# Expert steps that begin on the first token tiles' slots: an early table, blank rows made inside the loop, weights in pieces

**Profiler page.** One profiled execution on the slowest core, in us unless ns is written; L12 is line 12 of the kernel. 1 busy time (PEld: TensorE's weight loads), 2 busy tenths in 40 slices (PEclk: granted clock), 3 DMA queues, 4 the chain that ended last, 5 costly groups with the idle time before them and its releaser, 6 DMA issues.

```text
span 527.6 us, 8705 instructions
## 1 busy us (share of the span) xinstructions
PE 384.5 (73%) x1930; PEld 296.1 (56%) x1930; DVE 268.6 (51%) x977; ACT 235.4 (45%) x604; POOL 295.1 (56%) x435
## 2 busy tenths in 40 slices
PE   0678997958775787119999999999999999900000
PEld 0677855525443454018888888888888888700000
DVE  3888177996660436303666322222233332319997
ACT  0586743372543743204555555555555555500000
POOL 4624885888888884612556666666555556620000
PEclk9999998997996999758999999999999999965555
DMA  7941232224999989665545554455455545259996
GB/s 178 263 205 42 100 107 75 102 100 145 246 249 257 249 326 350 249 204 155 149 141 175 164 155 147 147 173 150 153 170 152 164 134 171 81 187 407 380 404 248
DMA packets 45734, 100.94 MB, mean 191 GB/s; under 512 B 8553, under 2 KB 26606, under 8 KB 44144
## 3 DMA queue, kind: packets, MB, share of 16 engines
q1 hardware_dynamic: 32672, 66.66, 40.6%
q0 software_dynamic: 12720, 33.64, 19.2%
q10 hardware_dynamic: 288, 0.03, 0.0%
HBM read 53.93 MB, written 47.55 MB: 192 GB/s over the span
## 4 chain that ended last, share of the span: by engine, by line
PE 47%; POOL 19%; DMA 11%; DVE 9%; issue 8%; ACT 3%; SPq 1%; POOLq 0%; DVEq 0%; ACTq 0%
PE two_banks L923 23%; POOL slots_dram L535 15%; PE two_banks L940 11%; DVE x_sb L1450 7%; DMA slots_dram<-loopb,slot_i 6%; PE two_banks L909 6%; DMA gu_w<-pairs_dram 3%; PE two_banks L929 3%; POOL pause L538 2%; PE two_banks L795 2%; POOL rstd L482 2%; DMA x_sb<-in_x 1%; ACT loopb L599 1%; PE two_banks L770 1%; DVE stats L1017 1%
## 5 line engine op out<-in xcount | busy, mean ns | idle before, releaser
L542 POOL DMA_INDIRECT pairs_dram<-routing,loopb x137 | 134.8, 984 | 103.5 <-issue 82.7
L535 POOL DMA_INDIRECT slots_dram<-loopb,slot_i x128 | 127.6, 997 | 51.4 <-issue 22.6
L923 PE MATMUL two_banks<-gu_w,routing 128*128 x548 | 142.9, 384 | 0.1
L1421 DVE TENSOR_TENSOR routing<-routing,two_banks 128x128 f32<-128x128 f32 x137 | 39.4, 287 | 160.5 <-ACT routing L687 147.7
L923 PEld LDWEIGHTS two_banks<-gu_w,routing 128*128 128x128 f32 x548 | 94.7, 193 | 7.9 <-issue 0.5
L682 ACT ACTIVATE routing<-two_banks 128x256 f32<-128x256 f32 x137 | 52.6, 384 | 85.9 <-PE two_banks L909 84.8
L940 PE MATMUL two_banks<-dn_w,routing 128*128 x274 | 81.8, 381 | 0.0
L909 PE MATMUL two_banks<-ident,loopb 128*128 128x128 f32 x274 | 53.2, 277 | 22.4 <-DMA loopb<-slots_dram 22.4
L770 PE MATMUL two_banks<-gu_w,sgu_w 128*128 128x512 f32 x128 | 62.9, 629 | 0.4 <-ACT loopb L610 0.4
L909 PEld LDWEIGHTS two_banks<-ident,loopb 128*128 128x128 f32 x274 | 39.0, 143 | 36.6 <-DMA loopb<-slots_dram 22.7
L1450 DVE SCALAR_TENSOR_TENSOR x_sb<-gu_w,wts,x_sb 128x256 f32<-128x256 f32 x128 | 51.0, 480 | 11.8 <-DMA gu_w<-pairs_dram 11.8
(11 more groups left out here) (234 smaller groups left out, 387.1 us busy)
## 6 DMA issues: line engine op xcount, KB each, us to landing
loopb<-slots_dram SPq DMA_DIRECT2D x137, 128.5 KB, 2.2
gu_w<-pairs_dram SPq DMA_DIRECT2D x32, 512.0 KB, 7.8
slots_dram<-gu_w SPq DMA_DIRECT2D x32, 257.0 KB, 15.4
gu_w<-in_gate_up SPq DMA_DIRECT2D x4, 2048.0 KB, 11.8
out<-x_sb SPq DMA_DIRECT2D x3, 1024.0 KB
dn_w<-in_down SPq DMA_DIRECT2D x1, 2304.0 KB, 15.9
pairs_dram<-routing,loopb POOLq DMA_INDIRECT x137, 2.6
x_sb<-in_x SPq DMA_DIRECT2D x2, 1024.0 KB, 13.4
```

The costliest lines, as they stand in the source:

```text
L535: pool.indirect_dma_start(out=slots_dram, out_offset=bass.IndirectOffsetOnAxis(ap=slot_i[:, at:at + 1], axis=0), in_=xg[:, r, 0:ROW], in_o ...
L542: pool.indirect_dma_start(out=pairs_dram, out_offset=bass.IndirectOffsetOnAxis(ap=xg[:, u % RING, D:ROW].bitcast(I32), axis=0), in_=yb[u % ...
L923: ins = pe.matmul(bank[2 + u % 2][:, 0:2 * I], xT[:, u % 2, c, :], w, start=(c == 0), stop=(c == KC - 1))
```

**Timings so far.**

| what | us |
|---|---|
| runs (3): median, lowest, highest | 532.5, 531.38, 534.62 |
| the profiled execution's own time | 529.38 |
| span of its trace | 527.6 |
| TensorE busy in the span | 384.5 (73%) |
| POOL busy in the span | 295.1 (56%) |
| DVE busy in the span | 268.6 (51%) |
| ACT busy in the span | 235.4 (45%) |

**Reference program.**

```python
x = x + attn(layernorm(x))            # 16 heads of 16, first 16 rows of each batch, 3 rounds
tokens = layernorm(x).reshape(-1, 256)
scores = sigmoid(tokens @ router_weight.T)            # 32 experts in 4 groups
topk_idx = 4 best of (scores + bias) within the 2 best groups
topk_w = 2.5 * scores[topk_idx] / sum(scores[topk_idx])
mixed = sum_k topk_w[k] * down_w[e_k] @ (silu(gate_w[e_k] @ t) * (up_w[e_k] @ t))
shared = shared_down @ (silu(shared_gate @ t) * (shared_up @ t))
x = x + mixed + shared
```

**Modification.**

1. **Early table.** `EARLY` = 32 expert tiles are taken from tiles 1 to 16 alone: the counts of the first two parts (a third product in `rank`, three small DVE operations in step 3) give each expert's full tiles, and `early_table` (step 12 on DVE, eleven small operations) the first 32 of them; PE turns it in front of its operation of step 12 (`turn_table(1)`), DVE keeps it in step 13. The loop's first 32 steps need no count of the rest.
2. **Late table.** The other steps' table is made behind tile 0's routing (`late_table`), turned by PE inside the loop behind the gate and up of step 5 (`turn_table(2)`, four products, as before), and kept by DVE there; PE then waits for it before it goes on to turn tile 7.
3. **The loop's first loads** wait for the scatters of their own ring slot only (`moved[u]`, u < 16): tile u = 0 for the first scatter of n = 28, u = 15 for the last of n = 31.
4. **Blank rows** are 128 rows behind the true counts, tile 0's among them, one row to a partition and descriptor. SP issues the 32 DMAs inside the loop, two behind each load from u = 16 to 31; the load of u = 32 waits for all of them. POOL's wait for them is gone.
5. **Weights.** Gate and up of experts 0 to 15 now wait for the slots of tiles 17 to 31 only, experts 16 to 25 for the tenth `up` and the tenth addition, 26 to 29 for the fourteenth `up` and the twelfth addition, the last two for the last `up`.
6. **Order.** `chosen` is cut into one more piece, `ROUTE_AT` spreads the routing of tiles 17 to 31 over steps 4 to 11 (4 to 9 before), and the last units of the attention are handed out a little earlier. `STAGE_AT` comes from a list of planned times of the steps: a stage is put where the scatters that it waits for should have landed. So `stage(27)` to `stage(30)` stand behind the attention and tile 0's scores, in front of the last six units that ACT takes part in; before, only `stage(30)` and `stage(31)` stood there, behind all units. The waits of ACT in the loop's step 0 for the additions are gone, since the places of the last four pairs' results are others.

```diff
-BLANK_ROWS = 2 * P
+EARLY = 32
+TABLE = 160
...
-UNITS_AT += [1, 1, 2, 2, 1, 2, 1]
+UNITS_AT += [1, 1, 2, 2, 0, 1, 1]
...
+TABLE_AT = 12
+TABLE_STEP = 5
...
+            sp.wait_ge(slots_ready, len(PARTS))
             for m in range(2):
...
+            sp.wait_ge(up_done, 10)
+            sp.wait_ge(pair_added, 10)
+            sp.dma_start(gu_w[:, 16:26], gate_up[:, 16:26]).then_inc(gu_in[1], 16)
...
-                if u >= RING:
+                if u < RING:
+                    sp.wait_ge(moved[u], 16 * len(range(u, TT * TOPK, RING)))
+                else:
...
             for u in range(FIXED):
+                if u == EARLY:
+                    sp.wait_ge(blanked, 16 * E)
+                    sp.wait_ge(tables_ready, 2)
                 load_tile(u)
+                if EARLY // 2 <= u < EARLY:
+                    for e in range(2 * u - EARLY, 2 * u - EARLY + 2):
+                        make_blank(e)
...
                 if t == 0:
-                    pool.wait_ge(blanked, 16 * E)
                     pool.wait_ge(slots_ready, len(PARTS) + 1)
...
-            units(BEFORE_LOGITS, len(UNITS))
             for n in STAGE_AT.get(("tail", 0), []):
                 stage(n)
+            units(BEFORE_LOGITS, BEFORE_LOGITS + 4)
             stage(TT - 1)
+            units(BEFORE_LOGITS + 4, len(UNITS))
...
+            def turn_table(nth):
+                pe.wait_ge(ecol_ready, nth)
+                for c in range(2 * nth):
+                    ins = pe.matmul(table_ps[:, c, :], ecol[:, c:c + 1], ident[:, :], start=True, stop=True)
+                ins.then_inc(table_turned, 1)
...
                 if step[0] in RANK_AT:
                     rank(RANK_AT[step[0]])
+                if step[0] == TABLE_AT + 1:
+                    turn_table(1)
...
             pe.wait_ge(tables_ready, 1)
+            pe.wait_ge(blanks_known, 1)
...
                     gate_up_of(u, eid(u))
+                    if u == TABLE_STEP:
+                        turn_table(2)
...
+                    if u == TABLE_STEP:
+                        pe.wait_ge(tables_ready, 2)
```

219 lines of the change are left out of this document (131 added, 88 removed).

**Forecast.** Two stretches were taken as limits, POOL's scatter, then PE's loop; loop start from 235.31 to 215.3 (-20.0), clock -1.2, late table +1.5, blanks +0.5 sum to -19.2 us: 532.5 to 513.3, range 502 to 525.

**Outcome.** New time over old: 0.9665, so faster.

The changed kernel takes **516.13 us** (median of 4 runs, 512.64 to 518.52), the kernel before 533.56 on the same chip (4 runs): ratio **0.9665**, 95% interval [0.9605, 0.9725]. The forecast was 513.3, with 502 to 525 as its range.

A forecast was written before the change was run, and what follows sets the result against it.

The forecast's parts named there:

- (c): Attention's third round: fewer waits for scatters on ACT, so logits at 164 and the attention's last product 6.2 us earlier.
- (a): Slots of tiles 17 to 31 on DVE: ready at 139.4, POOL stands 5.1 us and is 5.8 us late from there.
- (b): Early table in front of the second round's logits: DVE takes the logits at 144.0, 4.5 us late, bounds 0 and 7.
- (d): Behind the attention: scores at 193.5, four stages, wait for n = 26, 10.6 us of units; first tile turned at 215.3.
- (e): Other conditions of the first turn come earlier: n = 28 issued about 201.5, 9 us to land, tile there at 213.
- (f): Clock in the loop's first steps no longer low, since PE comes from the units: -1.2 us (0 to -1.6).
- (g): Late table at step 5 of the loop, four products and DVE's four copies: +1.5 us (0.5 to 4).
- (h): 32 blank DMAs inside the loop, for which the load of u = 32 waits: +0.5 us, bounds 0 and 13.
- The second: Rival: weights make scatters land late, stages n = 22 and 24 wait 4.5 us each; start about 224, 522 us; chance 0.15.
- The first: Rival: start still earlier, (a) and (b) at low ends and scatters landing in 2.7 us; start 204.5, 502.5 us; chance 0.15.
- The third: Rival: overlap of loop and scatter isn't had, only POOL's 9.79 us less 5.8 saved; 530.5 us; chance 0.05.
- The fourth: Rival: blanks fill the DMA engines, PE waits each step and falls to the lower clock; 540 us; chance 0.05.

The follow-up runs named there:

- e4: Changed kernel, but the loop's first load waits for all 128 scatters again: 529.35 us, ratio 0.9862 to the kernel before.
- e1: Changed kernel with the last routing piece of tiles 17 to 31 (maxima, slots) in front of the roots again: 514.98 us, ratio 0.9592 to the kernel before.
- e2: Changed kernel with the early table made in step 8 instead of step 12: 515.56 us, ratio 0.961 to the kernel before.
- e5: Changed kernel with the edits of e1 and e2 together: 513.83 us, ratio 0.974 to the kernel before.
- e3: Changed kernel with ACT's silu of the fourteenth pair in front of the four stages n = 27 to 30: 516.56 us, ratio 0.9638 to the kernel before.
- e12: Changed kernel with the last 4 MB of gate and up asked for together at the last up unit: 527.13 us, ratio 0.9898 to the kernel before.
- e11: Changed kernel with edits of e1, e2, e3, blanks spread over loads 8 to 31, stages 27 and 28 earlier: 503.71 us, ratio 0.9476 to before.

**Why the prediction was right, and where it was not.**

Sign, range and the main mechanism were right: the loop no longer waits for the whole scatter, and e4 shows that without this nearly nothing is gained. The size was too large by 5.6 us in the sum of the traces, and the term that failed is (c). What was gained lies behind tile 0's scores: from there to the first turn it was 35.6 us before, 21.8 in the prediction and 21.3 now. The scores themselves were to come 6.2 us earlier and came 0.7 us later. That the median misses the forecast by 2.8 us only, half of what the traces miss, is luck: the profiled execution of before lies 4.2 us below the median of its kernel, that of after 0.3.

- **(a)** Roots at 135.58 (134.2 said), slots at 140.75 (139.4), tile 17 at 141.03. POOL stood for 8.42 us and not 5.1, since it had reached tile 17 at 132.6; from there on it was 7.4 us late, within the bound of 8.
- **(b)** DVE took the logits at 146.03, 6.5 us late and not 4.5, near the bound of 7. The table's operations took the 2.3 us that were said. What was left out: PE waits 4.08 us for them, and the logits behind that took 1.87 us instead of 1.09, the two units behind those 4.56; in e1, at the same place, they took 1.08 and 3.70; the silu copy, and with it the exponential, came later for that.
- **(c), the step that failed:** "The turn is at 155.18 + 4.5 = 159.7. One stage stands in front, n = 22 [...] so the logits come at 164, 6.2 us earlier than now". The turn was at 162.95, the logits at 169.54, the end at 188.07: nothing gained. Two things made the third round late, where the prediction followed one: the second round's late end, (b), and the stage n = 20, whose scatter of n = 16 took 11.4 us to land. e1 and e2 show that either alone holds it, e5 that taking both away moves scores and start by 2.3 us. The turn was 3.25 us later than said, and from there to tile 0's scores it took 37.4 us where the prediction had 33.8 (159.7 to 193.5). Of these 3.6 us, 2.3 lie between the turn and the logits (6.6 us, 4.3 in the prediction), and not where the prediction looked: the stage n = 22 waited for no scatter and ACT kept the turn at once, but PE waited 1.92 us for a product of DVE that stands behind the roots, ran the next four products in 2.64 us instead of 1.88, and the logits in 1.96 instead of 1.09. The other 1.4 lie behind the logits: "the rest of the round keeps its length" failed by that. From 165 to 200 us the granted clock was 0.85, and 0.93 before. This is read from the trace; no run takes it apart.
- **(d)** From tile 0's scores to the first turn 21.3 us, and 21.8 was said; but the parts were others. n = 26 landed in 8.3 us, near the 9 taken, and nobody waited for it: the stage n = 30 came at 205.7, behind three others. In its place PE idled 5.31 us behind ACT's four stages, and ran the next products at a clock of 0.69. e3 shows it: without that wait the stretch is 3.7 us shorter.
- **(e)** n = 28 began at 209.17 and not at 201.5, since POOL waited 6.43 us for n = 27, which is staged behind tile 0's scores; it landed in 2.6 us and not in 9. The two errors cancel, and PE came last, as said.
- **(f)** -2.3 and not -1.2: the first two steps have no `down`, so at the full clock they take 1.18 us and not 1.63, which the sum had not allowed for. Its 6.5 us for three steps also run to a later piece of the chain; from first product to first product it was 6.3.
- **(g)** As said. **(h)** +1.6, within its bounds: the last blank was issued at 266.6 and load 32 at 272.85, PE waited 1.35. Ten steps of lead do cover the rest, until the start comes earlier: in e3 the same blanks cost 4.4 us.

The rivals. The second had the nearest start (224; the forecast 215.3, measured 221.66) but not the mechanism: no stage waited for 4.5 us, ACT's waits of this kind were 3.2 us in all, 14.8 before. What hides in such a row is shown by e2, where removing another wait turned 1.60 into 6.45. The first is out: weights were in flight and scatters late. The third is what e4 looks like. The fourth didn't come: the clock stayed at 1.00 in the loop, even in e3, where five steps were longer.

The early table held POOL for nothing like the 2 us that the prediction worked out as an objection: the four scatters from 141.03 to 144.83, beside the table's eleven operations, took 0.96 to 0.97 us each, as the prediction assumed. But the rule behind it, which the prediction quotes from the Trainium skill (SBUF — State Buffer, section "SBUF: two separate sides"), is borne out by other rows of the same trace: a scatter that begins while DVE is inside a long operation on two SBUF sources is held. The timeline of the changed kernel, in the second round's softmax:

```profile
148.20 0.69 DVE L1437 TENSOR_TENSOR routing<-routing,hst 128x512 f32<-128x512 f32 x1
148.63 1.10 POOL L561 DMA_INDIRECT slots_dram<-loopb,slot_i  x1 [0.19 <-issue]
```

The scatter ends 0.84 us after DVE's operation. So do those at 114.55, 170.49 and 184.81, which took 1.48, 1.35 and 1.34 us, and the one of 3.62 us in the earlier trace rows, where DVE's additions follow each other until 217.36. In the kernel before, one that begins at 170.80 inside L1158, which takes one of its sources from PE's results (`two_banks`) and has 0.40 us left, took 0.96 us, and scatters that were already under way when a long operation on two SBUF sources began took 0.95 to 1.02 us in all traces. So the price is what is left of DVE's work when the scatter begins, and of an operation of 0.2 us that is next to nothing.

**What to carry to other kernels.**

A small wait in the profile is no measure of what its removal gives: where two late things end side by side, each alone is worth nothing, and only a run without both shows the price. When a loop's start is freed from one condition, list every other one in the order of the queues (the tile, its weights in the same DMA queue, the engine that comes from elsewhere), since the last of them is the new start. Work put on an engine in front of what another engine waits for costs twice when that engine's clock falls behind the wait, as PE's did here: in front of such a stretch, the short operation goes first and the long row of stages second.

**What the runs showed of the hardware.**

- **The clock can differ between executions of the same instructions.** From 115 to 122 us the granted clock was 0.76 in the changed kernel and 1.00 in e3 (and in e12), with the same order and the same wait of 2.20 us ahead of it; the 32 products of the first round's probabilities took 2.27 us in the one and 1.39 in the other. The second round starts 3 us earlier in e3 and e12, a fifth of what this change gains, and no edit after it can be read without taking that out.
- **After which waits it fell:** behind PE's waits of 4.08 and 5.31 us products took 1.7 times as long (1.87 for 1.09, 6.17 for 3.70), behind one of 1.92 in the third round 1.4 times (2.64 for 1.88); behind waits of 0.41 and 2.10 (e11) they did not; behind one of 3.20 (e1) the logits took 1.08, behind one of 3.04 (e3) eight `down` products took 3.49 instead of 1.97.
- **Scatter and weights share.** An indirect DMA of POOL lands in 2.5 to 3 us alone and in 5 to 14 beside weights or blanks, while POOL's own pace stays at about 1.27 us each.
- **A scatter waits for DVE.** One that begins inside a long DVE operation on two SBUF sources ends 0.84 us after that operation (it took 1.10 to 1.48 us instead of 0.96 in the changed kernel, 3.62 before). Of 151 scatters that began with more than 0.2 us left of such an operation of 0.4 us or more, 140 over the fourteen traces ended 0.80 to 0.88 us after it.
